# Main slots of 160 edges instead of 128 in a sorted-edge graph network

**Trace summary.** One profiled execution on the slowest core, in us unless ns is written; L12 is line 12 of the kernel. 1 busy time (PEld: TensorE's weight loads), 2 busy tenths in 40 slices (PEclk: granted clock), 3 DMA queues, 4 the chain that ended last, 5 costly groups with the idle time before them and its releaser, 6 DMA issues. The chain is left out here.

```text
span 2929.3 us, 60409 instructions
## 1 busy us (share of the span) xinstructions
PE 2452.8 (84%) x13912; PEld 1830.2 (62%) x13912; DVE 1625.4 (55%) x6197; ACT 1120.3 (38%) x2563; POOL 1686.0 (58%) x1779
## 2 busy tenths in 40 slices
PE   1288888888658888887999999999765999999996
PEld 1166666678548788874555555555454777777774
DVE  6566666644756666661222222222264688888886
ACT  0277777740004455551222222222100455555554
POOL 0477777730323742227777777777433466666666
PEclk6588988885559999998999999999855999999998
DMA  9377777753559999995555555555355666666664
GB/s 370 110 209 206 207 210 211 205 155 108 171 151 296 339 333 318 316 302 145 150 158 151 157 150 157 152 156 152 108 173 152 188 200 199 202 203 198 200 198 132
DMA packets 675828, 578.29 MB, mean 197 GB/s; under 512 B 69279, under 2 KB 540745, under 8 KB 675716
## 3 DMA queue, kind: packets, MB, share of 16 engines
q1 hardware_dynamic: 530916, 341.46, 40.8%
q0 software_dynamic: 51648, 115.25, 14.0%
q10 hardware_dynamic: 93152, 120.16, 11.5%
HBM read 372.57 MB, written 204.03 MB: 197 GB/s over the span
## 5 line engine op out<-in xcount | busy, mean ns | idle before, releaser
L1572 POOL DMA_INDIRECT got<-part,idx_h x596 | 582.8, 978 | 181.5 <-issue 181.5
L817 POOL DMA_INDIRECT xx<-in_x,idx_t x392 | 377.0, 962 | 139.8 <-issue 118.3
L1651 DVE TENSOR_TENSOR mb<-psM,b2B 128x512 f32<-128x512 f32 x98 | 67.8, 691 | 540.4 <-PE psM L1609 540.4
L1400 POOL DMA_INDIRECT dst<-part,idx_h x188 | 178.2, 948 | 274.9 <-ACT ho L1435 164.2
L845 ACT ACTIVATE hh<-xx,nmr,rstd 128x128 f32<-128x128 f32 x784 | 311.0, 479 | 0.0
L1631 ACT ACTIVATE G<-psH,b1c 128x512 f32<-128x512 f32 x196 | 124.0, 683 | 432.0 <-PE psH L1603 432.0
L1806 ACT ACTIVATE z<-v,nmr,rstd 128x128 f32<-128x128 f32 x392 | 161.5, 482 | 281.8 <-DVE nmr L1833 281.8
L1248 PE MATMUL psAf<-ohf,rowsf 128*128 128x128 f32 x704 | 168.5, 416 | 102.8 <-DMA rowsf<-m_rows 46.3
L878 DVE BATCH_NORM_STATS2 stat<-xx 128x6 f32<-128x128 f32 x784 | 160.5, 277 | 164.0 <-issue 124.6
L1740 POOL TENSOR_TENSOR y<-z,gammaB 128x512 f32<-128x512 f32 x98 | 124.7, 1273 | 213.1 <-DVE o L1844 142.0
L1609 PEld LDWEIGHTS psM<-W2s,G 128*128 128x128 f32 x1568 | 182.3, 192 | 73.5 <-issue 73.5
(11 more groups left out here) (275 smaller groups left out, 5329.1 us busy)
## 6 DMA issues: line engine op xcount, KB each, us to landing
pt<-part SPq DMA_DIRECT2D x196, 256.0 KB
part<-ztile ACTq DMA_DIRECT2D x7, 3584.0 KB, 26.4
xx<-in_x SPq DMA_DIRECT2D x98, 256.0 KB
db<-local_rows SPq DMA_DIRECT2D x98, 256.0 KB
h_rows<-hh SPq DMA_DIRECT2D x98, 256.0 KB, 2.9
rows<-h_rows SPq DMA_DIRECT2D x392, 64.0 KB
x<-in_x SPq DMA_DIRECT2D x98, 256.0 KB
x1b<-xo ACTq DMA_DIRECT2D x98, 256.0 KB
```

Source lines behind the costliest of these rows:

```text
L817: nc.gpsimd.indirect_dma_start(out=xx[g % 8][:, 4 + j, :], out_offset=None, in_=x[:, :], in_offset=bass.IndirectOffsetOnAxis(ap=idx_t[:, g ...
L1400: nc.gpsimd.indirect_dma_start(out=tile[:, :], out_offset=None, in_=h1[:, :], in_offset=bass.IndirectOffsetOnAxis(ap=idx_h[:, g, j, 1:2], ...
L1572: nc.gpsimd.indirect_dma_start(out=got[g % 3][:, c, j, :], out_offset=None, in_=h1[:, :], in_offset=bass.IndirectOffsetOnAxis(ap=idx_h[:, ...
```

**Timings so far.**

- profiled execution, its own time: 2930.81 us
- span of its profile: 2929.3 us
- mean granted clock of TensorE: 0.886 of full speed
- TensorE (PE) busy: 2452.8 us, 84% of the span
- weight loads (PEld) busy: 1830.2 us, 62%
- VectorE (DVE) busy: 1625.4 us, 55%
- ScalarE (ACT) busy: 1120.3 us, 38%
- GpSimd (POOL) busy: 1686.0 us, 58%
- moved by DMA: 578.29 MB, 197 GB/s over the span

**Computes.**

```python
# layer 0, on h = relu(layernorm(x))
hw = h @ W
s1, s2 = hw @ a[:D_OUT, 0], hw @ a[D_OUT:, 0]
attention = softmax(leaky_relu(s1[src] + s2[dst], negative_slope=0.2))    # over all edges
x = x + segment_sum(attention[:, None] * hw[src], dst, num_segments=N_NODES)
# layer 1, on h = relu(layernorm(x))
msg_in = concatenate([h[src], h[dst], edge_attr_64], axis=-1)
m = gelu(msg_in @ W1 + b1) @ W2 + b2
agg = segment_sum(m, dst, num_segments=N) / maximum(cnt, 1.0)[:, None]
upd = gelu(concatenate([h, agg], axis=-1) @ U1 + b3) @ U2 + b4
x = x + (layernorm(upd + h) * gamma + beta)
# receivers, before sorting: dst = int(50000 * uniform ** 2)
```

**Change tried.** A main slot covers 160 edges (`WN`). The first 128 are handled as before. The extra 32 rows of four blocks share one tile `rest` of 128 rows: `quarter(k)` puts blocks 0, 2, 1, 3 in its quarters, so that each half of 64 rows holds two blocks whose sums lie in one PSUM tile. Two products of 64 rows and 256 columns a group add them, with a one-hot made from `dloc_q` (and `wgt_q`) and a ramp of 256. Far slots begin behind edge 160 of a block. The front's score tiles become 160 wide, for which one PSUM buffer `psB` is given up; PSUM tiles of the sums are split in halves; in layer 0 ScalarE's work trails by two more groups and its queue takes two of the four new loads and the load of `x4`, in the last stage the sums have one pair of PSUM tiles instead of two.

```diff
+Q = 32
+WN = P + Q
...
-                    link(nc.vector.tensor_scalar(n1[:, :], per[:, :], -1.0, 0.0, ALU.add, ALU.max))
+                    link(nc.vector.tensor_scalar(n1[:, :], per[:, :], -1.0 - Q, 0.0, ALU.add, ALU.max))
...
-                    link(nc.vector.tensor_scalar(shift[:, :], shift[:, :], -float(P), float(P), ALU.mult, ALU.add))
+                    link(nc.vector.tensor_scalar(shift[:, :], shift[:, :], -float(P), float(WN), ALU.mult, ALU.add))
...
-            psSd = front.enter_context(nc.psum_tensor("psSd", [P, 4, P], F32))
+            psSd = [front.enter_context(nc.psum_tensor(f"psSd{c}", [P, 2, WN], F32)) for c in range(2)]
...
-                db = [sb(f"db{r}", [P, 4 * P]) for r in range(R)]
+                db = [sb(f"db{r}", [P, 4 * WN]) for r in range(R)]
...
-                ohT = [sb(f"ohT{q}", [P, 4, P]) for q in range(4)]
+                ohT = [sb(f"ohT{q}", [P, 4, WN]) for q in range(4)]
...
-                psB = [ctx.enter_context(nc.psum_tensor(f"psB{u}", [P, P], F32)) for u in range(2)]
+                psB = ctx.enter_context(nc.psum_tensor("psB", [P, P], F32))
...
-                                past(pe, s2_ok, g6 - 1)
+                                past(pe, s2_ok, g6)
                                 for j in range(4):
-                                    nc.tensor.matmul(psB[g6 % 2][:, j:j + 1], hT[g6 % 4][:, j, :], wa2[:, :], start=True, stop=True)
+                                    nc.tensor.matmul(psB[:, j:j + 1], hT[g6 % 4][:, j, :], wa2[:, :], start=True, stop=True)
...
-                                    ins = nc.tensor.matmul(psSd[row_of, k, :], s2z[g7 % 4][:, k, NQ - 1 - g7:2 * NQ - 1 - g7],
-                                                           ohT[g7 % 4][:, k, :], start=False, stop=(g7 == NQ - 1 and k == 3))
+                                    ins = nc.tensor.matmul(psSd[k // 2][row_of, k % 2, :], s2z[g7 % 4][:, k, NQ - 1 - g7:2 * NQ - 1 - g7],
+                                                           ohT[g7 % 4][:, k, :], start=False, stop=(g7 == NQ - 1 and k % 2 == 1))
...
+                        nc.vector.tensor_copy(dloc_q[:, :], psT2[:, 0, 0:NQ])
+                        nc.vector.tensor_scalar(wgt_q[:, :], psT2[:, 1, 0:NQ], sm[:, 5:6], None, ALU.mult)
...
+        def quarter(k):
+
+            return 2 * (k % 2) + k // 2
...
+            rest = [sb(f"rest4{q}", [P, D]) for q in range(4)]
+            oh = [sb(f"oh4{q}", [P, K + 2, P]) for q in range(4)]
...
                             held(sp, l_agg, g - 3)
                             for k in range(K):
                                 sp.dma_start(rows[q][:, k, :], h_rows[bass.ds(starts[k], P), :]).then_inc(l_rows[q], 16)
+                            for k in range(2):
+                                sp.dma_start(rest[q][Q * quarter(k):Q * quarter(k) + Q, :], h_rows[P:EPAD][bass.ds(starts[k], Q), :]).then_inc(l_rest[q], 16)
                             sp.dma_start(pt[q][:, :, :], part_g[bass.ds(g, 1)].rearrange("g p j n -> (g p) j n")).then_inc(l_part[q], 16)
-                            held(sp, l_mm, g - 3)
-                            sp.dma_start(x4[q][:, :, :], x_g[bass.ds(g, 1)].rearrange("g p j d -> (g p) j d")).then_inc(l_x[q], 16)
                     pipelined(sp, emit, ITER, 2, 4, REST)
...
                             pe.wait_ge(l_oh, g + 1)
+                            past(pe, l_aT, 2 * (g - 1))
+                            pe.wait_ge(l_rest[q], 16 * K * turn)
+                            for h in range(2):
+                                nc.tensor.matmul(psA[q % 2][h][:, :, :], rest[q][2 * Q * h:2 * Q * h + 2 * Q, :],
+                                                 oh[q][2 * Q * h:2 * Q * h + 2 * Q, K:K + 2, :], start=True, stop=False)
+                            pe.wait_ge(l_part[q], 16 * turn)
+                            for h in range(2):
+                                nc.tensor.matmul(psA[q % 2][h][:, :, :], ident[:, :], pt[q][:, h::2, :], start=False, stop=False)
                             pe.wait_ge(l_rows[q], 16 * K * turn)
-                            past(pe, l_aT, g - 1)
-                            pe.wait_ge(l_part[q], 16 * turn)
                             for k in range(K):
-                                nc.tensor.matmul(psA[q % 2][:, k, :], rows[q][:, k, :], oh[q][:, k, :], start=True, stop=False)
-                                ins = nc.tensor.matmul(psA[q % 2][:, k, :], ident[:, :], pt[q][:, k, :], start=False, stop=True)
+                                ins = nc.tensor.matmul(psA[q % 2][k % 2][:, k // 2, :], rows[q][:, k, :], oh[q][:, k, :], start=False,
+                                                       stop=(k // 2 == 1))
                             ins.then_inc(l_agg, 1)
...
+                        if live(5):
+                            act.wait_ge(l_aggr, g5 + 1)
+                            past(act, l_rec, g5 - 3)
+                            nc.scalar.activation(std[q5][:, :], mv[q5][:, :, 1], ACT.Sqrt, bias=eps[:, :]).then_inc(l_std, 1)
+                            held(act, l_new, g5 + 1)
+                            act.dma_start(x1_g[bass.ds(g5, 1)].rearrange("g p j d -> (g p) j d"), xo[q5][:, :, :]).then_inc(l_st[q5], 16)
                         if live(0):
-                            act.wait_ge(l_agg, g + 1)
-                            past(act, l_mm, g - 3)
-                            nc.scalar.copy(aT[q][:, :, :], psA[q % 2][:, :, :]).then_inc(l_aT, 1)
-                        if live(5):
-                            held(act, l_h, g5 + 1)
-                            act.dma_start(h1_g[bass.ds(g5, 1)].rearrange("g p j d -> (g p) j d"), ho[q5][:, :, :]).then_inc(l_ho[q5], 16)
-                        if live(4):
-                            act.wait_ge(l_shift, g4 + 1)
-                            past(act, l_ho[q4], 16 * (turn4 - 1))
+                            starts = starts_of(act, mybir.EngineType.Activation, K * g + 2, 2)
+                            held(act, l_agg, g - 3)
+                            for k in range(2, 4):
+                                act.dma_start(rest[q][Q * quarter(k):Q * quarter(k) + Q, :], h_rows[P:EPAD][bass.ds(starts[k - 2], Q), :]).then_inc(l_rest[q], 16)
+                            held(act, l_mm, g - 3)
+                            act.dma_start(x4[q][:, :, :], x_g[bass.ds(g, 1)].rearrange("g p j d -> (g p) j d")).then_inc(l_x[q], 16)
+                        if live(2):
+                            act.wait_ge(l_agg, g2 + 1)
+                            past(act, l_mm, g2 - 1)
+                            for h in range(2):
+                                nc.scalar.copy(aT[q2 % 2][:, h::2, :], psA[q2 % 2][h][:, :, :]).then_inc(l_aT, 1)
...
-                                ins = nc.vector.tensor_scalar(oh[q][:, k, :], iota_f[:, :], dloc[:, s], wgt[:, s], ALU.is_equal,
-                                                              ALU.mult)
-                            ins.then_inc(l_oh, 1)
+                                nc.vector.tensor_scalar(oh[q][:, k, :], iota_f[:, :], dloc[:, s], wgt[:, s], ALU.is_equal, ALU.mult)
+                            s = bass.ds(g, 1)
+                            nc.vector.tensor_scalar(oh[q][:, K:K + 2, :].rearrange("p s n -> p (s n)"), iota2[:, :], dloc_q[:, s], wgt_q[:, s], ALU.is_equal,
+                                                    ALU.mult).then_inc(l_oh, 1)
...
-                psA = [ctx.enter_context(nc.psum_tensor(f"psA6{u}", [P, K, P], F32)) for u in range(2)]
+                psA = [ctx.enter_context(nc.psum_tensor(f"psA6{h}", [P, 2, P], F32)) for h in range(2)]
...
                                 held(sp, u_agg, g - 3)
                                 for k in range(K):
                                     sp.dma_start(rows[q][:, k, :], m_rows[bass.ds(starts[k], P), :]).then_inc(u_rows[q], 16)
+                                for k in range(K):
+                                    sp.dma_start(rest[q][Q * quarter(k):Q * quarter(k) + Q, :], m_rows[P:EPAD][bass.ds(starts[k], Q), :]).then_inc(u_rest[q], 16)
                                 held(sp, u_turn, g - 3)
                                 held(sp, u_h4, g - 3)
                                 sp.dma_start(hb[q][:, :, :], hb_g[bass.ds(g, 1)].rearrange("g p j d -> (g p) j d")).then_inc(u_hb[q], 16)
-                                held(sp, u_sum, g - 3)
+                                held(sp, u_sum, 2 * (g - 3))
...
-                                past(pe, u_sum, g1 - 1)
+                                past(pe, u_sum, 2 * g1)
                                 pe.wait_ge(u_oh, g1 + 1)
+                                pe.wait_ge(u_rest[q1], 16 * K * turn1)
+                                for h in range(2):
+                                    nc.tensor.matmul(psA[h][:, :, :], rest[q1][2 * Q * h:2 * Q * h + 2 * Q, :],
+                                                     oh[q1][2 * Q * h:2 * Q * h + 2 * Q, K:K + 2, :], start=True, stop=False)
```

(88 more changed lines are left out.)

49 lines of the change are left out of this document (27 added, 22 removed).

**Predicted.** It took half-clock far stretches, TensorE in the last stage and full transfers in the first layer's main stage as limits. Terms -94 + 55 + 20 + 8 gave -11 us: 2,920 us, between 2,875 and 2,970.

**Effect.** Run time went up by 0.85%.

The kernel takes 2958.26 us (median of six) after the change, against 2932.92 us before: a ratio of 1.0085, with a 95% interval of 1.0068 to 1.0101. It is about 25 us slower. The profiled execution after took 2954.42 us. One of six executions took 12,064.76 us, with a mean granted clock of 0.198 of full speed; it is left out of the ratio.

What follows compares the result with a forecast made beforehand.

Steps and rivals of the forecast that it cites:

- The saving: Picking loop and two far passes at half clock: 48 fewer far slots give back 20 and 74 us, together 94 us.
- Layer 0's main stage: First layer's main stage: transfers are full, so 64 KB more per group, 4.5% of roughly 430 us, cost 20 us.
- The pair in the last stage: Last stage, TensorE fully busy: the extra 64-row pair streams half the columns of existing 64-row products, costing about 55 us.
- The strongest way to the other side: Main stages: ScalarE's and SyncE's queues become the limit, 0.4 us more a group, about 2,960 us; slower given 0.27.
- The front: Front of the kernel: wider broadcasts and score products cost an estimated 8 us.

**Why the prediction was wrong.**

The forecast was 2,920 us, 11 us faster than before; the measured time is 2958 us, about 25 us slower. The range of 2,875 to 2,970 us held it, the sign did not.

**The main cause.** The saving came in full; the two main stages took back more than it. The last stage grew by 81 us, because TensorE, which sets its pace, spends 0.83 us more in each of 98 groups on the extra pair of 64-row products. Layer 0's main stage grew by 38 us, because the extra loads fill the two queues that issue them. With the pair left out of both stages the kernel took 2891 us against 2930 us before on the same chip; with the extra loads left out it took 2913 us.

**The saving: right.** 48 far slots fewer a layer were to give back 94 us, from the loop that picks the far receivers' scores and the two far passes, which ran at a granted clock of 0.50. They gave back 100 us: 20 in the picking loop and 40 in each far pass.

**The pair in the last stage: the term mis-sized, 55 forecast, 81 measured.** The forecast priced the pair at half of the busy time of 64-row products elsewhere in the kernel, 0.56 us a group. The pair's own records fit that roughly: 0.63 us from start to start. What it left out is that the neighbours pay too: the products ahead of the pair and behind it each lose about 0.1 us. With half the columns the stage became 20 us shorter, so streaming accounts for 0.42 us a group and some 0.41 us does not depend on the columns; about 0.2 us of that lies within the pair and 0.2 us at its neighbours. With all 128 rows in place of 64, twice the streaming, the neighbours were back at their old times and the stage took 730.1 us against 729.6. So the fixed part comes with 64-row products among 128-row ones, and here it is as large as what the pairing saves.

The Trainium skill, in "TensorEngine Tiling (Array Packing)", section Key Properties, says: "Mode switching requires drain". It gives no time. The traces agree in that a price appears where the number of rows changes; but 0.1 us of the 0.41 lies between the pair's own two passes, where it does not change, and no run shows a drain itself.

The loads play no part in that stage as long as the pair is there: without the four extra loads a group it took 729.3 us. Without the pair it took 667 us, not the 649 us of before; TensorE then waited 14.6 us for a load that SyncE issues behind the extra ones, and SyncE's queue had no waits left.

**Layer 0's main stage: the mechanism wrong, 20 forecast, 38 measured.** The forecast read a DMA share of 1.09 and TensorE's 52.5 us of waits for a load as full transfers, and charged the extra 64 KB by their bytes. But what was full was SyncE's queue, before the change already: its pauses came to 4 us of 420, and it waited for no engine to release a tile. So TensorE's waits for `pt` in the kernel before were, as far as that trace tells, waits for a late issue. Nor did the transfers set the pace: with the extra loads left out, so with the bytes of before, the stage took 431 us with TensorE full, the pair included, at a DMA share of 1.05 in one stretch. With 2 rows in each extra load in place of 32 it took 480 us, against 472 with all of them. What counts is the time of the queues that issue. ScalarE's two extra issues take 0.96 us of its queue with 32 rows and 0.98 us with 2, and the read of their two starts into registers takes 1.09 us a group on average; with these, the load of `x4` that was moved there and its own work, ScalarE and its queue pause for 9 us in 455. When only its two small loads were left, the stage took 484 us. SyncE's queue, with two more loads and one (`x4`) less, pauses for 8 us in 455: with only its two small loads, and none on ScalarE, the stage took 465 us, and TensorE waited for what SyncE issues last. Relieving one queue leaves the other, so the same bytes by two loads of 64 rows on SyncE alone still took 480 us. Against the 465 us with 2 rows in each, the size of those loads costs 15 us; at least part of this is SyncE's own issue time (1.13 us for the two in place of 0.73).

The Trainium skill, in "Trainium Kernel Development and Optimization", section Key Constraints, says that issuing DMAs from several engines only saves the sequencer's issue time. The runs agree with it: here that time was short on both queues, and two small loads lengthened the stage from 431 to 465 us on one of them and to 484 us on the other, where reading their starts came on top.

**The strongest way to the other side: half right.** The forecast had named these queues as the rival, at 0.4 us a group in the main stages and about 2,960 us. Layer 0 lost 38.3 us in 98 groups, 0.39 us each. But the last stage, which got four issues more on SyncE, lost nothing by them; the rest of the way to 2958 us is what the pair cost beyond its term. That the two times nearly meet is luck: 0.4 us a group over both main stages is 78 us, which on top of the forecast's 2,920 gives about 2,998 us and not 2,960.

**The front: right in size.** 8 us were estimated, 5.2 measured; in the other runs, with the same front, it was 1 to 7 us.

**What stays open.** No run leaves out ScalarE's register read and keeps its issues, so their shares of its cost are read from traces only. What the extra 64 KB would cost if both queues had room, no run shows. Why small loads issue a little slower on ScalarE's queue (the stage is 8 us longer with 2 rows a load than with 32) is not shown. How SyncE's time per group divides between issuing, register reads and waiting for room in its queue was not separated.

**What to carry to other kernels.**

Where TensorE sets the pace, a small product with fewer rows is to be priced from start to start of its neighbours, before and behind it, not by its own records: two 64-row products side by side among 128-row ones took as long here as two full ones. Where transfers look full, count the issues and register reads on each queue as well as the bytes, and look for a queue that never pauses: SyncE's showed in the trace before the change. Then try the same issues with hardly any bytes. A fixed cost in each of 98 groups, twice, outweighs a saving that only the crowded blocks bring.

**What the runs showed of the hardware.**

- Two 32-bit products of 64 rows and 256 columns among 128-row ones, in a stage where TensorE is otherwise full, stream side by side in 0.42 us and cost about 0.41 us more, half of it at their neighbours; two of 128 rows take 0.86 us and cost the neighbours nothing.
- Two issues of loads with starts from registers take ScalarE's queue 0.96 us with 32 rows of 512 bytes each and 0.98 us with 2. On SyncE's queue two took 0.73 us with 2 rows, 0.84 us with 32 and 1.13 us with 64. Reading two starts into registers took ScalarE's queue 1.09 us on average.
- A DMA share near 1 is no proof that bytes are the limit: the run with SyncE's two small loads alone shows 0.99 over 370 us of the stage, and there the extra bytes were 2 KB a group; with the extra loads left out, one stretch shows 1.05, with TensorE full.
